# Attention, output projection and 4-bit MLP on 8 cores: decoding by credit behind the context division, x in four blocks, deeper rings

### Which function is being tuned?

```python
def reference(x, Wqkv, Wproj, bproj, gate_up_packed, gate_up_scales, down_packed, down_scales):
    # x (4, 4096, 2048); 16 heads of 128; all in float32
    q, k, v = heads(x @ Wqkv.T)                      # per row of the batch
    attn = softmax(q @ k.T / sqrt(128))
    out = merge_heads(attn @ v) @ Wproj.T + bproj
    x = layernorm(x + out)                           # mean, variance, 1e-5
    w_gu = dequant_fp4(gate_up_packed, scales)       # (11264, 2048), groups of 128
    w_down = dequant_fp4(down_packed, scales)        # (2048, 5632)
    gate, up = split(x @ w_gu.T)
    y = (silu(gate) * up) @ w_down.T
    y = y / sqrt(mean(y * y) + 1e-6)
    return layernorm(x + y)
```

### Which lines change?

The fill is weighted (`step_weight`): of 240 parts of a block the first step has 30, the others 14 each. In the fourth slot Q's products spread over 20 steps and K and V begin at step 24. VectorE's decoding is one stream for all blocks that earns a credit in each step and spends at most about 1300 ns of it at once, in no step with sums of x operands and not in the last two of a block; the products of a block's last step are read, then the context is divided, then the sums follow. What is left of the decoding is done at the end of the seventh slot. The code buffers go from 2 to 3 and the turned context buffers from 2 to 4. A chunk of x lies as four blocks, in halves of the rows and of the tokens; each is loaded as the product that read its place last ends. In the first slot the early steps of attention stand ahead of a chunk's first product and after its second one. The loads of the residual rows and of the projection's weights are spread over the last slot. Shapes of `x` and all indices of the rings follow; the host lays x out in the same blocks.

```diff
@@ -49,7 +49,9 @@
 
 EARLY = 12
 PAIR_SLOTS = 4
-KV_HOLD = (14, 16)
+KV_HOLD = (20, 24)
+CODE_RING = 3
+TURNED_RING = 4
 
 
 def slot_bundles(s):
@@ -99,18 +101,26 @@
     return 7 * sum(PRODUCT_UNITS[kind] for _, kind, _ in slot_bundles(s))
 
 
+def step_weight(i):
+
+    block, r = divmod(i, 16)
+    return 240 * block + (30 + 14 * (r - 1) if r else 0)
+
+
 def fill_target(n):
 
     s, i = divmod(n, STEPS)
-    total = fill_units(s + 1)
+    total, end = fill_units(s + 1), step_weight(STEPS)
     if s == 0:
-        return total * max(0, i + 1 - EARLY) // (STEPS - EARLY)
+        first = step_weight(EARLY)
+        return total * max(0, step_weight(i + 1) - first) // (end - first)
     if s == PAIR_SLOTS - 1:
         q, (hold, go_on) = 7 * PRODUCT_UNITS["Q"], KV_HOLD
         if i < go_on:
             return q * min(i + 1, hold) // hold
-        return q + (total - q) * (i + 1 - go_on) // (STEPS - go_on)
-    return total * (i + 1) // STEPS
+        first = step_weight(go_on)
+        return q + (total - q) * (step_weight(i + 1) - first) // (end - first)
+    return total * step_weight(i + 1) // end
 
 
 def product_steps(kind):
...
@@ -162,6 +172,11 @@
     return 16 * (u // 2 + 1)
 
 
+def ctx_stores(c, j):
+
+    return 64 * ((c - j) // TURNED_RING + 1)
+
+
 def dequant_units(c):
 
...
@@ -250,7 +265,7 @@
             return nc.dram_tensor(name, shape, dt, kind=kind).ap()
 
         ein = "ExternalInput"
-        self.d_x = dram("xc", [B, CHUNKS, 128, HC, 512], F32, ein)
+        self.d_x = dram("xc", [B, CHUNKS, 2, 2, 128, HC // 2, 256], F32, ein)
         self.d_xrows = dram("xrows", [TOK, H], F32, ein)
         self.d_wqkv = dram("wqkvc", [2, 3, 128, HC, 256], F32, ein)
         self.d_wp = dram("wpc", [4, 128, HC, 512], F32, ein)
...
@@ -326,17 +341,18 @@
         self.h1b = [at(r5 + 4096 * j, f"h1b{j}", [128, H], F16) for j in range(2)]
 
         self.xs = at(r4, "xs", [128, 3, HC // 2, 256], BF16)
-        self.pk = [at(r4 + 12288 + 1024 * j, f"pk{j}", [128, 256], I32) for j in range(2)]
-        self.sc = [at(r4 + 14336 + 1024 * j, f"sc{j}", [128, 512], F16) for j in range(2)]
-        self.bits = [at(r4 + 16384 + 4096 * j, f"bits{j}", [128, 1024], I32) for j in range(2)]
-        self.sgn = at(r4 + 24576, "sgn", [128, 1024], I32)
+        self.pk = [at(r4 + 12288 + 1024 * j, f"pk{j}", [128, 256], I32) for j in range(CODE_RING)]
+        self.sc = [at(r4 + 15360 + 1024 * j, f"sc{j}", [128, 512], F16) for j in range(CODE_RING)]
+        self.bits = [at(r4 + 18432 + 4096 * j, f"bits{j}", [128, 1024], I32) for j in range(2)]
+        self.sgn = at(r4 + 26624, "sgn", [128, 1024], I32)
         self.lastT = [at(r5 + 14048 + 64 * j, f"lastT{j}", [128, 16], F32) for j in range(4)]
         self.hy = at(r5 + 12000, "hy", [128, 512], F32)
 
         self.statZ = at(r5 + 14112, "statZ", [128, 4, 6], F32)
         self.P = [at(r5 + 2048 * j, f"P{j}", [128, 1024], BF16) for j in range(3)]
         self.ctxg = at(r5 + 6144, "ctxg", [128, 4, 128], BF16)
-        self.ctxt = [at(r5 + 8192 + 1024 * j, f"ctxt{j}", [128, 512], BF16) for j in range(2)]
+        self.ctxt = [at(o, f"ctxt{j}", [128, 512], BF16)
+                     for j, o in enumerate((r5 + 8192, r5 + 9216, r4 + 30720, r4 + 31744))]
         self.ones = at(r5 + 10368, "ones", [128, 128], BF16)
         self.rcp = at(r5 + 10624, "rcp", [128, SLOTS * QBLOCKS, 2, 2], F32)
         self.rcpx = at(r5 + 11648, "rcpx", [128, 4], F32)
...
@@ -496,14 +511,20 @@
 
     pe_plain(t, S, M)
     for b, (_, kind, ch) in enumerate(slot_bundles(0)):
+        first = (kind == "Q" or ch >= 4) and not exact
+        if first:
+            pe_early_step(t, S, M, 2 * (ch - 1))
         k = 0
         for _, end in pe_bundle(t, S, M, b):
-            if end and kind == "KV" and k in (1, 3) and not exact:
-                n = 2 * (ch - 1) + k // 2
-                pe_scores(t, S, M, n, exact)
-                if n >= 2:
-                    pe_context(t, S, M, n - 2)
             k += end
+            if first and end and k == 1:
+                pe_early_step(t, S, M, 2 * (ch - 1) + 1)
+
+
+def pe_early_step(t, S, M, n):
+    if n >= 2:
+        pe_context(t, S, M, n - 2)
+    pe_scores(t, S, M, n, False)
 
 
 def pe_row_max(t, S, M, s):
...
@@ -876,11 +897,14 @@
     act_plain(a, S, M)
     g = 0
     for b, (_, kind, ch) in enumerate(slot_bundles(0)):
+        first = (kind == "Q" or ch >= 4) and not exact
+        if first:
+            act_exp(a, S, M, 2 * (ch - 1))
         for k in range(7):
             act_product(a, S, M, g)
             g += 1
-            if kind == "KV" and k in (1, 3) and not exact:
-                act_exp(a, S, M, 2 * (ch - 1) + k // 2)
+            if first and k == 0:
+                act_exp(a, S, M, 2 * (ch - 1) + 1)
     for n in range(0 if exact else EARLY + 2, SLOTS * STEPS):
         act_exp(a, S, M, n)
         last = n % STEPS == STEPS - 1
...
@@ -1017,17 +1041,19 @@
     v.wait_ge(S.deq_part, 2 * u + 2)
     v.tensor_tensor(out=bits[:].bitcast(BF16).rearrange("p (j k) -> p j k", j=4),
                     in0=bits[:].bitcast(F16).rearrange("p (j k) -> p j k", j=4),
-                    in1=M.sc[u % 2][:].unsqueeze(1).to_broadcast([128, 4, 512]),
+                    in1=M.sc[u % CODE_RING][:].unsqueeze(1).to_broadcast([128, 4, 512]),
                     op=ALU.mult).then_inc(S.deq_done, 1)
     yield 1220
 
 
 DEQUANT_NS = 4 * 560 + 2 * 1220
-
-
-def dve_block_units(v, S, M, c, exact):
-
-    for u in () if exact else dequant_units(c):
+STEP_NS = DEQUANT_NS * DEQ_UNITS // (16 * DEQ_BLOCKS)
+STEP_MOST = 1300
+
+
+def dve_all_units(v, S, M, exact):
+
+    for u in range(0 if exact else DEQ_UNITS):
         yield from dve_dequant(v, S, M, u)
 
 
@@ -1038,20 +1064,18 @@
     return kind == "KV" and k >= 4 and s * CHUNKS + ch + 1 < SLOTS * CHUNKS
 
 
-def dve_after_product(v, S, M, g):
+def dve_sums_behind(v, S, M, g):
 
 
     b, k = divmod(g, 7)
     s, kind, ch = BUNDLES[b]
-    gc = s * CHUNKS + ch + 1
     if dve_sums_follow(g):
         if ORDER[k] == "m5":
-            M.operands = dve_x_operands(v, S, M, gc)
+            M.operands = dve_x_operands(v, S, M, s * CHUNKS + ch + 1)
         next(M.operands)
     if (s, kind, ch, ORDER[k]) == (PAIR_SLOTS - 1, "KV", CHUNKS - 1, "m6"):
         for _ in dve_weight_sums(v, S, M, "Q", 1):
             pass
-    return g + 1
 
 
 def dve_ctx_evac(v, S, M, c):
@@ -1066,10 +1090,10 @@
                     in0=ctx[:, :, :, 0:128],
                     in1=M.rcp[:, c].unsqueeze(3).to_broadcast([128, 2, 2, 128]),
                     op=ALU.mult).then_inc(S.ctx_evac, 1)
-    if c >= 2:
-        v.wait_ge(S.ctx_stored[c % 2], 64 * (c // 2))
+    if c >= TURNED_RING:
+        v.wait_ge(S.ctx_stored[c % TURNED_RING], 64 * (c // TURNED_RING))
     v.wait_ge(S.ctx_evac, c + 1)
-    v.transpose(out=M.ctxt[c % 2][:], in_=M.ctxg[:].rearrange("p q d -> p (q d)")
+    v.transpose(out=M.ctxt[c % TURNED_RING][:], in_=M.ctxg[:].rearrange("p q d -> p (q d)")
                 ).then_inc(S.ctx_turned, 1)
 
 
@@ -1401,37 +1425,41 @@
         next(one, None)
     for _ in dve_x_operands(v, S, M, 1):
         pass
-    g = 0
-    while g < slot_end(0):
+    for g in range(slot_end(0)):
         dve_product(v, S, M, g)
-        g = dve_after_product(v, S, M, g)
+        dve_sums_behind(v, S, M, g)
+    g = slot_end(0)
+    units = dve_all_units(v, S, M, exact)
+    credit = 0
     for s in range(SLOTS):
         if exact:
             dve_row_max(v, S, M, s)
         for i in range(STEPS):
             n = s * STEPS + i
-            if i % 16 == 0:
-                units = dve_block_units(v, S, M, n // 16 - 1, exact) if n else iter(())
-                count = len(dequant_units(n // 16 - 1)) if n else 0
-                spent = 0
-            busy = False
-            while g < DONE_AT[n]:
-                dve_product(v, S, M, g)
-                busy = busy or dve_sums_follow(g)
-                g = dve_after_product(v, S, M, g)
-            if s == PAIR_SLOTS - 1 and i in (9, 12):
-                for _ in dve_weight_sums(v, S, M, "K" if i == 9 else "V", 1):
+            made = range(g, DONE_AT[n])
+            g = DONE_AT[n]
+            for one in made:
+                dve_product(v, S, M, one)
+                if i % 16 < 15:
+                    dve_sums_behind(v, S, M, one)
+            if i % 16 == 15:
+                dve_ctx_evac(v, S, M, n // 16)
+                for one in made:
+                    dve_sums_behind(v, S, M, one)
+            if s == PAIR_SLOTS - 1 and i in (10, 14):
+                for _ in dve_weight_sums(v, S, M, "K" if i == 10 else "V", 1):
                     pass
-                busy = True
-            while not busy and i % 16 < 15 and spent < count * DEQUANT_NS * (i % 16 + 1) // 15:
+            credit += STEP_NS if n >= 16 else 0
+            spent = 0
+            while credit > 0 and spent < STEP_MOST and i % 16 < 14 and not any(map(dve_sums_follow, made)):
```

(103 more changed lines are left out.)

### What did one profiled run look like?

One profiled execution on the slowest core, in us unless ns is written; L12 is line 12 of the kernel. 1 busy time (PEld: TensorE's weight loads), 2 busy tenths in 40 slices (PEclk: granted clock), 3 DMA queues, 4 the chain that ended last, 5 costly groups with the idle time before them and its releaser, 6 DMA issues.

```text
span 4008.8 us, 82919 instructions; the slowest of 8 cores (3985.8 to 4008.8 us)
## 1 busy us (share of the span) xinstructions
PE 3865.7 (96%) x31713; PEld 2478.1 (62%) x31713; DVE 2283.3 (57%) x4101; ACT 1436.3 (36%) x1739; POOL 215.8 (5%) x403
## 2 busy tenths in 40 slices
PE   7899999998999999999899999999999999999998
PEld 5788787886888878888664444444444444444443
DVE  3456666666666666666226766666313586665036
ACT  1155555554555555555672221112100121111001
POOL 1100000000000000000000000000001000000010
PEclk9999999999999999999999999999999999999999
DMA  7757667476575665746726522222358232223474
GB/s 116 117 110 146 132 130 149 107 163 127 127 159 120 145 131 127 149 119 151 161 58 184 184 103 92 85 84 106 132 153 278 100 141 112 85 86 125 152 238 167
DMA packets 348534, 536.04 MB, mean 134 GB/s; under 512 B 184432, under 2 KB 263280, under 8 KB 327024
## 3 DMA queue, kind: packets, MB, share of 16 engines
q1 hardware_dynamic: 301056, 329.84, 26.7%
q0 software_dynamic: 43488, 179.33, 23.5%
q10 hardware_dynamic: 3600, 21.50, 1.3%
HBM read 564.13 MB, written 115.34 MB: 169 GB/s over the span
## 4 chain that ended last, share of the span: by engine, by line
PE 86%; DMA 5%; DVE 5%; issue 2%; another core or an unknown queue 1%; ACT 1%; POOL 0%; DVEq 0%; SPq 0%; ACTq 0%; POOLq 0%
PE pS L619 13%; PE pJ L469 12%; PE pC L568 10%; PE pS L549 9%; PE pJ L479 8%; PE pC L619 8%; PE pS L691 8%; PE pJ L619 6%; PE pJ L591 5%; DMA x<-xc 3%; PE pJ L691 3%; PE pC L691 3%; DMA sc<-gsc 2%; DVE x L955 1%
## 5 line engine op out<-in xcount | busy, mean ns | idle before, releaser
L791 ACT ACTIVATE P<-pS 128x1024 bf16<-128x1024 f32 x1024 | 1033.8, 1026 | 588.0 <-PE pS L549 585.4
L568 PE MATMUL pC<-V,P 128*128 128x129 bf16 x8192 | 640.4, 222 | 56.2 <-DVE ctxg L1065 55.6
L549 PE MATMUL pS<-Q,K 128*128 128x512 bf16 x2048 | 616.0, 383 | 2.7 <-DVE V L990 2.4
L568 PEld LDWEIGHTS pC<-V,P 128*128 128x128 bf16 x8192 | 538.4, 98 | 112.2 <-issue 66.9
L469 PE MATMUL pJ<-x,wq 128*128 128x256 bf16 x2256 | 324.3, 275 | 23.2 <-DVE V L990 17.1
L691 PE MATMUL pS<-wd,hffnT 128*128 128x512 bf16 x1408 | 305.2, 379 | 0.0
L469 PEld LDWEIGHTS pJ<-x,wq 128*128 128x128 bf16 x2256 | 215.1, 99 | 97.0 <-issue 29.4
L1244 DVE BATCH_NORM_STATS2 statY<-y 128x6 f32<-128x512 f32 x60 | 40.6, 691 | 370.3 <-ACT y L858 370.2
L691 PEld LDWEIGHTS pS<-wd,hffnT 128*128 128x128 bf16 x1408 | 137.8, 98 | 166.1
L469 PE MATMUL pJ<-xs,ws 128*128 128x256 bf16 x1504 | 221.0, 276 | 10.6 <-DVE V L990 7.9
L1489 POOL DMA_DIRECT2D x<-xc x256 | 138.0, 558 | 1723.0 <-PE pJ L479 1678.2
(11 more groups left out here) (182 smaller groups left out, 5457.6 us busy)
## 6 DMA issues: line engine op xcount, KB each, us to landing
x<-xc POOLq DMA_DIRECT2D x256, 512.0 KB, 10.9
wraw<-wraw_scr SPq DMA_DIRECT2D x88, 1024.0 KB, 4.8
wd<-wdn_scr SPq DMA_DIRECT2D x173, 512.0 KB, 3.8
wraw_scr<-bits SPq DMA_DIRECT2D x88, 512.0 KB, 5.7
wdn_scr<-bits SPq DMA_DIRECT2D x44, 512.0 KB, 5.2
T<-xrows SPq DMA_DIRECT2D x16, 1024.0 KB, 8.9
h_scr<-T ACTq DMA_DIRECT2D x16, 1024.0 KB, 6.5
res<-h_scr POOLq DMA_DIRECT2D x16, 1024.0 KB, 8.9
```

Source lines behind the costliest of these rows:

```text
L549: mm = t.matmul(M.pS[n % 2][:, h * 512:(h + 1) * 512], M.K[s % 2][:, l, kt * 128:(kt + 1) * 128], M.Q[s % 2][:, l, qc * 512:(qc + 1) * 512 ...
L568: mm = t.matmul(M.pC[:, o:o + 129], M.P[n % 3][:, h * 512 + qt * 128:h * 512 + (qt + 1) * 128], M.V[s % 2][:, 2 * p + h, l, :], start=(p = ...
L791: a.activation(out=M.P[n % 3][:], in_=M.pS[n % 2][:], func=AF.Exp, bias=0.0, scale=NORM).then_inc(S.exp_done, 1)
```

### How fast was the old version?

| what | before |
|---|---|
| time, median of 3 runs | 4012.0 us (4010.34 to 4013.58) |
| the profiled execution's own time | 4010.32 us |
| its span on the slowest core | 4008.8 us (cores 3985.8 to 4008.8) |
| TensorE (PE) busy | 3865.7 us, 96% |
| VectorE (DVE) busy | 2283.3 us, 57% |
| ScalarE (ACT) busy | 1436.3 us, 36% |
| GpSimd (POOL) busy | 215.8 us, 5% |
| 16 DMA engines, mean rate | 134 GB/s |

### What did the forecast say?

TensorE has work nearly every moment until about 1920 us and loses waits for VectorE. Terms 42 + 10 + 9 + 7 = 68 us, of which 60 kept, gave 3952 us, range 3920 to 3986.

### Did it help?

The kernel now needs 1.5% less time.

| what | after |
|---|---|
| times of three runs | 3944.82, 3952.12, 3952.51 us |
| ratio to the kernel before, 95% interval | 0.9845 [0.9823, 0.9867], at 4012.0 us this is 3949.8 us |
| the profiled execution's own time | 3952.51 us (before 4010.32 us) |
| its span on the slowest core | 3951.0 us (before 4008.8 us) |
| TensorE's mean granted clock on that core | 0.992 (before 0.988) |

A forecast was written before the change was run, and what follows sets the result against it.

The forecast's parts named there:

- VectorE's reasons for being late: Until about 1920 us: 45.9 us for codes, 35.3 us for turned-context stores (25.5 in one piece), and decoding forced ahead of the division.
- the double first share of products: In a block's first step: twice the mean fill, which covers the division.
- Waits for the division: TensorE's thirty waits for the division of the context buffer, 55.6 us in all: 42 us taken off.
- as do a few elsewhere: Some 6 us of short waits stay in the last slot, which has no fill, and a few stay elsewhere.
- Waits for V and Q behind 200 us: TensorE's waits for V and Q products not yet read, behind 200 us: 10 us off with smaller pieces of decoding.
- The first slot: x arrives earlier, block by block: 9 us off the 14.6 us idle from 100 to 200 us.
- The granted clock: Below full just where idle time clusters; with shorter idle times perhaps 7 us of 26 us lost work comes back.
- Its 26 us of lost work in the clusters: Lost to low clock: 9 us from 100 to 200, 10 from 900 to 1240, 7 from 1920 to 2150.
- The way to the other side: Capped decoding piles up at the seventh slot's end, stores and code loads run late: 4025 us; slower given 0.03.

### Why was the prediction right, and where its steps were not?

The prediction was 3952 us, with 3920 to 3986 as the range, and the kernel took 3949.8 us by its ratio of 0.9845 [0.9823, 0.9867] to 4012.0 us. The whole came out right, but of its four terms one was close, and the others missed in ways that made up for each other. That it came within 3 us is in part luck: the terms summed to 68, of which 60 were kept, and they measured 29.5, 8.2, 0.6 and about 18.6, together 57 of the 59 us by stages.

**The main cause.** Ahead of the last slot, and outside one place in the fourth, TensorE no longer waits 1 to 3 us at the block ends for a division that VectorE was late with, and so no longer works at a low clock behind such waits. (A block is 16 steps of attention; at its end VectorE divides the context by its row sums, and TensorE may write the next block's only then.) Two parts of the change remedy this: the division goes ahead of the sums of x operands, and the first step of a block has twice the mean share of products. With both undone in the changed kernel it took 3986.5 us (a single run) in place of 3952.5, 34 us more: TensorE's waits for the division went from 26.1 to 57.5 us (55.6 in the kernel before), its waits for products from 14.2 to 3.7, and its work lost to the clock from 3.7 to 16.7. The 24 blocks behind the fourth slot took 738.5 us beside 740.2 before and 717.7 after, so that there these two parts explain nearly all. With only the order undone it took 3953.9 us, with only the weights undone 3956.1 us (its ratio, from another chip, puts it up to 14 us above the changed kernel). With the four loads of an x chunk issued at once again it took 28 us more (ratio 0.9914), nearly all of it up to the end of the third slot (a slot is eight blocks). And the last slot went from 142.8 to 129.5 us. With its big loads issued together again it was still 129.5, so four turned-context buffers suffice for it; whether spread loads would suffice with two was not run. These 34, 28 and 13 us do not add up to the 59, as the parts overlap and the change has new costs too.

The prediction named as VectorE's reasons for being late its waits for codes (45.9 us), its wait for the store of a turned context (25.5 us), and decoding forced out ahead of the division. The store was one, in the last slot. With two code buffers again VectorE waited 43.3 us for codes and the time stayed at 0.9845. With the decoding forced out as before, but the sums behind the division, TensorE's waits for the division were only 10.7 us. At the block ends it was the two sums of x operands, 2.4 us, that stood ahead of the division. The prediction had the double first share of products as what covers the division; the runs show the order as its substitute.

**The terms of the sum.**
- Waits for the division, 42 of 55.6 us forecast to go: 29.5 went (55.6 to 26.1). The step that failed was "as do a few elsewhere", about 8 us beside the last slot's 6: the last slot kept 6.9 us, as forecast, but one wait of 18.5 us came in the first block of the fourth slot, where the kernel before had lost 13.4 us in shorter waits.
- Waits for V and Q behind 200 us, 10 forecast: before, V 11.9, Q 7.7, pa 1.4 and the weights 1.4 are 22.4 us; after, 14.2 us. 8.2 went, so this term held in size. But 7.7 of it is the one wait for Q, in the fourth slot. That smaller pieces of decoding shorten these waits is shown by the old pace put back alone: 26.4 us.
- The first slot, 9 us forecast from x arriving earlier: the first division starts 0.6 us earlier. The first load of x takes TensorE 27.0 us of waiting in place of 21.4 (24.7 to 31.0 in eight more executions with the new layout of x, 22.2 in one more with the old), and with the loads issued at once the first division came at 214.7 us. So loading in pieces gave up to 9 us here, as forecast (the first load was also some 3 us slower in that execution, and the row itself varies by 6.5 us), and the start took most of it back.
- The granted clock, 7 us forecast: TensorE's work lost to it from 200 us to 2100 us went from 22.3 to 3.7 us, so 18.6 came back. This was the term sized too small. The prediction saw the clock low only where idle time clusters. But 13.5 us of the loss lay outside these stretches, 6.8 from 206 to 900 us and 6.7 from 1170 to 1890, where the mean clock rounds to 0.99 or 1.00, in short slow stretches behind waits of about 2 us; all of it went. At the end of one block, for example, a wait of 2.1 us cost 1.7 us more (3 us at 0.84 and 3 us at 0.59). Its 26 us of lost work in the clusters, on the other hand, counted idle time at a low clock as work.

**The step that was missing.** The prediction saw x in four blocks as an earlier arrival, worth something only in the first slot. It is worth more than that as a quieter transfer. Issued at once, four loads held the DMA share at 1.01 to 1.05 from 637 to 649 us, and a store of decoded weights issued 0.4 us behind the first of them took 17.0 us to land, beside a median of 5.8. From 206 to 2020 us waits of VectorE for such stores were 97.6 us so, and 33.4 us with the loads apart, while its waits for x itself were 5.8 us. Of the 27 us by stages 18 came behind the first division, where TensorE's waits for products went from 14.2 to 32.1 us with it, and 9 ahead of it. The Trainium skill, page "DMA: Bandwidth & Descriptors", section "Queues, rings and completion order", says that each DMA engine takes turns between the queues it has work for, a packet at a time; the trace agrees that loads of GpSimd's queue slow a store of SyncE's.

**The way to the other side** was decoding that falls behind and a late queue, 4025 us. Nothing piled up at the end of the seventh slot, whose last block took 30.1 us. A late queue came once, on a small scale, and for another reason than the cap. In the fourth slot two weight loads of 1 MB and four of x are issued within 3.2 us. In the changed kernel's timelines of POOL, SP and DVE:

```profile
906.71 0.53 POOL L1627 DMA_DIRECT2D wq<-wqkvc  x1 [23.40 <-PE pJ L494]
907.23 0.54 POOL L1628 DMA_DIRECT2D wq<-wqkvc  x1
907.75 2.14 POOL L1526 DMA_DIRECT2D x<-xc  x4
...
908.88 20.39 SPq L1693 DMA_DIRECT2D ctxt_scr<-ctxt  x4
929.36 5.44 SPq L1682 DMA_DIRECT2D wraw_scr<-bits  x1
...
940.72 0.29 DVE L1027 TENSOR_SCALAR bits<-pk 128x256 int32<-128x256 int32 x1 [17.88 <-DMA wraw_scr<-bits]
```

The four small context stores take SyncE 20.4 us to issue, the store of weights behind them is late, VectorE stands 17.9 us at its next unit of decoding, and with it the division: TensorE waits 18.5 us. With the old pace of decoding and all else new SyncE is held just as long:

```profile
917.98 20.85 SPq L1693 DMA_DIRECT2D ctxt_scr<-ctxt  x4
```

But there VectorE decodes only two units of weights until SyncE is free again, and two buffers suffice; with the new pace it comes to a third unit at 922.8 us, while the store that frees its buffer is issued only at 929.36. The eight blocks took 248.5 us so, and 265.3 with the new pace (259.2 in an execution of a kernel that is equal up to there). So the new pace, which the prediction counted as a gain, is a loss in this one place. With pace and order both old the kernel took 3947.1 to 3955.1 us, as much as with both new, as they cost 23 us in blocks 1 to 23 and 32 to 55 and save 19 in the fourth slot.

**What was argued and is not shown:** that the first load of x is slower because its runs are half as long (the profile has 512 packets more on GpSimd's queue, 44000 for 43488); it was not run apart. Open is also why loads at once cost 1.3 us only behind the fourth slot, where VectorE's waits for stores of gate and up weights were 10.6 us from 1190 to 1900 us beside 56.1 us from 206 to 900.

### What carries over to other kernels?

When two parts of a change remedy the same wait, undoing one can show almost nothing (here 1.4 and 3.6 us for a pair worth 34); undo both before either is called worthless, and do one alone on the kernel before. Two parts can also hide each other by opposite signs, so compare stages and not only the whole: the new pace of decoding gained in most slots and lost as much in one. Size a wait of TensorE by its length and by the clock behind it: here 1.7 us more behind about half of the waits of 2.1 us, and nothing behind those of 1.05 us. Read a large load on one queue also as a delay for every small store on the others: spread its pieces, and put no in-order engine behind a store just where a large load begins. A third buffer for the decoded weights might serve as well; it was not run.

### What did the runs show of the hardware?

- Waits of 1.05 to 1.07 us for the division left the granted clock at 1.00, eleven times of eleven. Waits of 2.10 or 2.11 us were followed by a slow stretch 11 times of 19 in two kernels (3 us windows at 0.63 and 0.80 behind one, 0.84 and 0.59 behind another). That so short a wait can have a slow stretch behind it, and as often has none, was not expected.
- A store of 512 KB issued 0.4 us behind the first of four 512 KB loads of another queue took 17.0 us to land; the median of such stores in that kernel was 5.8 us.
- Issuing a store can itself take long while the DMA engines are full: four stores of 32 KB took SyncE 20.4 us (DMA share 1.04 from 909 to 930 us) beside 1.9 us elsewhere, and in the last slot of the kernel before 26.15 us (share 1.00 to 1.08 from 1941 to 1965 us). The last is the origin of VectorE's 25.5 us wait for a turned-context store there. From the timeline of SP of the kernel before:

```profile
1937.54 26.15 SPq L1656 DMA_DIRECT2D ctxt_scr<-ctxt  x4
```
